# LayerNorm by halves, ten late rotation products in three places (6, 3, 1), six rotation products in the blocks

**Profiler page.** The page is one execution under the profiler, slowest core; times in us unless marked ns, Lnnn a source line. Parts: engine busy times, 40 slices in busy tenths (PEclk is TensorE's granted clock), DMA queues, the critical chain, the costliest instruction groups (busy, mean ns, idle before and its releaser), DMA issues. The chain is left out here.

```text
span 393.7 us, 5887 instructions; the slowest of 8 cores (384.8 to 393.7 us)
## 1 busy us (share of the span) xinstructions
PE 338.1 (86%) x2060; PEld 275.8 (70%) x2060; DVE 271.6 (69%) x461; ACT 198.9 (51%) x368; POOL 151.1 (38%) x203
## 2 busy tenths in 40 slices
PE   1468799999999999999769697966598699999994
PEld 1458677777777677788548694645473699999993
DVE  2468986899799967996996335999746445344324
ACT  2455465459533664367435467323345475566531
POOL 3256253213231213133646345762103067555640
PEclk9959899999999999998988699867599898999999
DMA  6990331050000370007000160000299536554201
GB/s 188 321 303 37 107 73 14 0 161 0 1 2 0 107 215 0 2 0 109 0 0 1 28 216 8 7 0 2 52 304 383 195 103 220 161 163 130 57 0 53
DMA packets 21444, 36.65 MB, mean 93 GB/s; under 512 B 4648, under 2 KB 6440, under 8 KB 20904
## 3 DMA queue, kind: packets, MB, share of 16 engines
q1 hardware_dynamic: 19016, 34.42, 27.8%
q0 software_dynamic: 2400, 1.87, 3.0%
HBM read 32.67 MB, written 4.92 MB: 95 GB/s over the span
## 5 line engine op out<-in xcount | busy, mean ns | idle before, releaser
L1060 PE MATMUL pj<-xt_hi,w_hi 128*128 128x256 f32 (+4 forms) x240 | 93.2, 388 | 15.0 <-ACT dt_heads L657 6.9
L1062 PE MATMUL pj<-xt_hi,w_lo 128*128 128x256 f32 (+4 forms) x240 | 84.5, 352 | 0.0
L1061 PE MATMUL pj<-xt_lo,w_hi 128*128 128x256 f32 (+4 forms) x240 | 84.3, 351 | 0.0
L1060 PEld LDWEIGHTS pj<-xt_hi,w_hi 128*128 128x128 f32 (+1 forms) x240 | 48.5, 202 | 24.3 <-issue 14.3
L619 ACT ACTIVATE raw<-pj 128x512 f32<-128x512 f32 (+1 forms) x46 | 23.5, 510 | 64.4 <-PE pj L1062 64.1
L1061 PEld LDWEIGHTS pj<-xt_lo,w_hi 128*128 128x128 f32 (+1 forms) x240 | 48.6, 203 | 8.3 <-issue 3.7
L1062 PEld LDWEIGHTS pj<-xt_hi,w_lo 128*128 128x128 f32 (+1 forms) x240 | 48.2, 201 | 5.8
L831 DVE SCALAR_TENSOR_TENSOR even_blocks<-raw,scan_vectors,even_blocks 128x256 f32<-128x256 f32 (+1 forms) x84 | 47.0, 623 | 0.2
L464 POOL COPY halo<-raw 128x3 f32<-128x3 f32 x46 | 14.0, 306 | 68.4 <-ACT odd_blocks L620 41.7
L831 DVE SCALAR_TENSOR_TENSOR odd_blocks<-raw,scan_vectors,odd_blocks 128x512 f32<-128x512 f32 x54 | 38.4, 774 | 0.1
L1653 PE MATMUL gu_ps<-xt_hi,gu_w_hi 128*128 128x256 f32 x128 | 36.7, 287 | 0.9 <-DVE xt_lo L1570 0.9
(11 more groups left out here) (232 smaller groups left out, 747.7 us busy)
## 6 DMA issues: line engine op xcount, KB each, us to landing
gu_w_raw<-in_w_gate SPq DMA_DIRECT2D x16, 256.0 KB, 3.8
gu_w_raw<-in_w_up SPq DMA_DIRECT2D x16, 256.0 KB, 4.0
dn_w_raw<-rotated_dram SPq DMA_DIRECT2D x16, 256.0 KB, 2.7
u_tiles<-in_u SPq DMA_DIRECT2D x3, 1024.0 KB, 10.7
odd_blocks<-in_w_in SPq DMA_DIRECT2D x10, 256.0 KB, 11.3
odd_blocks<-in_w_out SPq DMA_DIRECT2D x2, 1024.0 KB, 8.2
odd_blocks<-in_w_down SPq DMA_DIRECT2D x8, 256.0 KB, 7.9
rotated_dram<-odd_blocks SPq DMA_DIRECT2D x8, 256.0 KB, 2.9
```

The source lines that it names most:

```text
L1060: nc.tensor.matmul(dst, w_hi[:, n, k, 0:m], hi[:, k], start=(k == 0), stop=False)
L1061: nc.tensor.matmul(dst, w_hi[:, n, k, 0:m], lo[:, k], start=False, stop=False)
L1062: ins = nc.tensor.matmul(dst, w_lo[:, n, k, 0:m], hi[:, k], start=False, stop=(k == KD - 1))
```

**Old kernel.**

| what | us |
|---|---|
| median of 3 runs | 392.61 (390.74 to 392.77) |
| the profiled execution's own time | 395.51 |
| span of its slowest core, core 4 (all cores 384.8 to 393.7) | 393.7 |
| TensorE busy, mean granted clock of core 4 | 338.1 (86%), 0.919 |
| VectorE, ScalarE, GpSimd busy | 271.6, 198.9, 151.1 |
| first output product starts, last ends | 282.16, 295.4 |
| `x1` starts (waits for the late loads) | 297.39 |
| Hadamard products of the LayerNorm's result start, end | 307.94, 313.5 |
| gate and up products of step 0 start | 314.43 |
| TensorE busy in 60 to 160, and in 316 to 394 | 100.0 of 100, 72.7 of 78 |

**Computes.**

```python
x = x + mamba_block(layernorm(x))          # D_INNER 1024, state 128, conv 4
    # ... y = chunked_scan(...) + x * D;  yg = y * silu(z)
    # yn = yg * rsqrt(mean(yg * yg) + EPS) * norm_weight;  return yn @ out_proj_w.T
x = x + ffn(layernorm(x))
    # x = fwht(x * SU_ug) / 64               (512 wide)
    # x = silu(x @ W_gate.T * ...) * (x @ W_up.T * ...)      (2048 wide)
    # x = fwht(x * SU_dp) / 64               (2048 wide)
    # return x @ W_down.T * (Wscale_dp * 64)
```

**Change tried.** Two rotation products move from the blocks to the late ones: six in the blocks, at other slots (one in block 3), and ten late. The last four tiles of the output projection run first for tokens 0 to 127 and then for tokens 128 to 255, and the LayerNorm runs for each of the halves in turn. The late products stand in three places of TensorE's program: six between the transposes of the two halves, three behind the second transposes, and one, into a bank of the down products, behind the Hadamard products. ScalarE's copies are placed to match. All ten late loads are issued ahead of the gate and up weights, of which two steps went ahead of them before.

```diff
 ROT_CHUNKS = 2
-ROT_ROWS = 4
+ROT_ROWS = 3
 EARLY = ROT_CHUNKS * ROT_ROWS
...
 LOW = P // NI
-ROT_SLOTS = {slot: n for n, slot in enumerate([(1, i) for i in (1, 3, 5, 7, 9)] + [(2, i) for i in (1, 5, 9)])}
+ROT_SLOTS = {slot: n for n, slot in enumerate([(1, i) for i in (3, 7)] + [(2, i) for i in (1, 3, 7)] + [(3, 3)])}
 assert len(ROT_SLOTS) == EARLY
...
         rot = [m[:].rearrange("p t c -> p (t c)").rearrange("p (b c) -> p b c", c=DM) for m in (z, rot_mem)]
-        assert ROT_ROWS * DM == TI * OWN
+        assert ROT_ROWS * DM <= TI * OWN
         same_low = sb("same_low", [P, LOW])
...
             def load_rot(c):
-                sp.dma_start(rot[c], wd[:, c * ROT_ROWS:(c + 1) * ROT_ROWS]).then_inc(rot_in[c], 16)
+                sp.dma_start(rot[c][:, 0:ROT_ROWS], wd[:, c * ROT_ROWS:(c + 1) * ROT_ROWS]).then_inc(rot_in[c], 16)
 
...
                 sp.wait_ge(rot_done, ROT_ROWS * (c + 1))
-                sp.dma_start(ro[:, c * ROT_ROWS:(c + 1) * ROT_ROWS], rot[c]).then_inc(rot_out, 16)
+                sp.dma_start(ro[:, c * ROT_ROWS:(c + 1) * ROT_ROWS], rot[c][:, 0:ROT_ROWS]).then_inc(rot_out, 16)
 
...
 
+        def late_bank(n):
+            return (gu_ps[0], gu_ps[1], dn_ps[0], dn_ps[1])[n % 2 + 2 * (n == LATE - 1)]
+
         def sign(i, k):
...
             wd, ro = (w.rearrange("(p b) c -> p b c", b=NI) for w in (w_down, rotd))
-            for e in range(2):
-                load_gu(sp, e)
             for n in range(LATE):
                 sp.dma_start(spare[:, n, :], wd[:, EARLY + n, :]).then_inc(residual_and_late_in, 16)
-            for e in range(2, GU_RAW):
+            for e in range(GU_RAW):
                 load_gu(sp, e)
...
 
-            pool.wait_ge(var_ready, OT)
-            nc.gpsimd.tensor_scalar(ve[:], mv[:, :, 1], EPS, None, ALU.add).then_inc(root_step, 1)
-            pool.wait_ge(root_step, 1)
-            nc.gpsimd.tensor_tensor(rs[:], ve[:], neg_half[:], ALU.pow).then_inc(rs_ready, 1)
+            for i in range(OT):
+                pool.wait_ge(root_step, i + 1)
+                nc.gpsimd.tensor_tensor(rs[:, i:i + 1], ve[:, i:i + 1], neg_half[:, i:i + 1], ALU.pow).then_inc(rs_ready, 1)
+            pool.wait_ge(xn_done, OT)
             for e in range(NI):
...
 
-                    act.wait_ge(out_done, TI)
+                    act.wait_ge(out_done, TI - YR + OT)
                 act.wait_ge(dn_in[n % DN_RAW], 16 * (n // DN_RAW + 1))
...
             high_weights(1)
-            for n in range(LATE):
+
+            def take_late(n):
                 act.wait_ge(late_ps, n + 1)
-                nc.scalar.activation(spare[:, n, :], gu_ps[n % 2][:], ACT.Copy).then_inc(late_done, 1)
+                nc.scalar.activation(spare[:, n, :], late_bank(n)[:], ACT.Copy).then_inc(late_done, 1)
+
+            for n in range(LATE - 4):
+                take_late(n)
             for k in range(KD):
...
                                      scale=su_ug[:, k:k + 1]).then_inc(xt_hi_done, 1)
+            take_late(LATE - 4)
+            take_late(LATE - 3)
+            take_late(LATE - 2)
             for o in range(KD):
...
                 nc.scalar.activation(xh_hi[:, o, :], hr_ps[o % 2][:, 0:OWN], ACT.Copy).then_inc(xh_hi_done, 1)
+            take_late(LATE - 1)
             high_weights(2)
...
                     chain.inc(nc.vector.tensor_scalar(wsc, wsc, float(INTER) ** -0.5, None, ALU.mult))
-            dve.wait_ge(out_done, TI)
             dve.wait_ge(g_rs_done, 1)
             dve.wait_ge(residual_and_late_in, 16 * (1 + LATE))
-            for i in range(OT):
+
+            def norm(i):
+                dve.wait_ge(out_done, TI - YR + 1 + i)
                 nc.vector.scalar_tensor_tensor(x1[:, i, :], o_ps[i][:], g_rs[:, i:i + 1], x1[:, i, :], ALU.mult, ALU.add)\
                     .then_inc(x1_done, 1)
-            for i in range(OT):
                 dve.wait_ge(x1_done, i + 1)
-                chain.inc(nc.vector.bn_stats(stats[:, i, :], x1[:, i, :]))
-            for i in range(OT):
-                chain.wait(dve, OT - 1 - i)
+                chain.link(dve, nc.vector.bn_stats(stats[:, i, :], x1[:, i, :]))
                 nc.vector.bn_aggr(mv[:, i, :], stats[:, i, :]).then_inc(var_ready, 1)
-            dve.wait_ge(rs_ready, 1)
-            dve.wait_ge(var_ready, OT)
-            for i in range(OT):
+                dve.wait_ge(var_ready, i + 1)
+                nc.vector.tensor_scalar(ve[:, i:i + 1], mv[:, i, 1:2], EPS, None, ALU.add).then_inc(root_step, 1)
+
+            def apply(i):
+                dve.wait_ge(rs_ready, i + 1)
+                dve.wait_ge(var_ready, i + 1)
                 nc.vector.tensor_scalar(xn[:, i, :], x1[:, i, :], mv[:, i, 0:1], rs[:, i:i + 1], ALU.subtract, ALU.mult)\
                     .then_inc(xn_done, 1)
+
+            norm(0)
+            apply(0)
+            norm(1)
+            apply(1)
 
...
         def _(pe):
-            def out_tile(t):
+            def out_half(t, i):
                 wo_hi, wo_lo = (w[:, out_slot(t)].rearrange("p k m -> p (k m)") for w in (w_hi, w_lo))
                 pe.wait_ge(lo_done, t + 1)
-                for i in range(OT):
-                    tok = slice(i * P, (i + 1) * P)
-                    hi, lo = yg_hi[:, t % YR, tok], yg_lo[:, t % YR, tok]
-                    nc.tensor.matmul(o_ps[i][:], hi, wo_hi, start=(t == 0), stop=False)
-                    nc.tensor.matmul(o_ps[i][:], hi, wo_lo, start=False, stop=False)
-                    ins = nc.tensor.matmul(o_ps[i][:], lo, wo_hi, start=False, stop=(t == TI - 1))
-                ins.then_inc(out_done, 1)
-
-            for t in range(TI):
-                if t == TI - 1:
-
-                    pe.wait_ge(ones_set, 2)
-                    pe.wait_ge(sq_summed, TI)
-                    for i in range(OT):
-                        ins = nc.tensor.matmul(n_ps[:, i:i + 1], sqa[:, i * P:(i + 1) * P], ones[:], start=True, stop=True)
-                    ins.then_inc(norm_ps, 1)
-                out_tile(t)
-            pe.wait_ge(residual_and_late_in, 16 * (1 + LATE))
-            for n in range(LATE):
-                if n >= 2:
-                    pe.wait_ge(late_done, n - 1)
-                nc.tensor.matmul(gu_ps[n % 2][:], tile_had[:], spare[:, n, :], start=True, stop=True).then_inc(late_ps, 1)
-            pe.wait_ge(xn_done, OT)
-            for k in range(KD):
-                for i in range(OT):
+                tok = slice(i * P, (i + 1) * P)
+                hi, lo = yg_hi[:, t % YR, tok], yg_lo[:, t % YR, tok]
+                nc.tensor.matmul(o_ps[i][:], hi, wo_hi, start=(t == 0), stop=False)
+                nc.tensor.matmul(o_ps[i][:], hi, wo_lo, start=False, stop=False)
+                return nc.tensor.matmul(o_ps[i][:], lo, wo_hi, start=False, stop=(t == TI - 1))
+
+            def transpose_half(i):
+                pe.wait_ge(xn_done, i + 1)
+                for k in range(KD):
                     c0 = k % 2 * OWN + i * P
                     ins = nc.tensor.transpose(xt_ps[k // 2][:, c0:c0 + P], xn[:, i, k * P:(k + 1) * P], ident[:])
-                if k % 2:
-                    ins.then_inc(xnt_ps, 1)
+                    if i == OT - 1 and k % 2:
+                        ins.then_inc(xnt_ps, 1)
+
+            for t in range(TI - YR):
+                for i in range(OT):
+                    ins = out_half(t, i)
+                ins.then_inc(out_done, 1)
+            for i in range(OT):
+                for t in range(TI - YR, TI):
+                    if i == 0 and t == TI - 1:
+
+                        pe.wait_ge(ones_set, 2)
+                        pe.wait_ge(sq_summed, TI)
+                        for h in range(OT):
+                            ins = nc.tensor.matmul(n_ps[:, h:h + 1], sqa[:, h * P:(h + 1) * P], ones[:], start=True, stop=True)
+                        ins.then_inc(norm_ps, 1)
+                    ins = out_half(t, i)
+                ins.then_inc(out_done, 1)
+            transpose_half(0)
+            pe.wait_ge(residual_and_late_in, 16 * (1 + LATE))
+
+            def late_rotate(n):
+                if n == LATE - 1:
+                    pe.wait_ge(x1_done, OT)
+                elif n >= 2:
+                    pe.wait_ge(late_done, n - 1)
+                nc.tensor.matmul(late_bank(n)[:], tile_had[:], spare[:, n, :], start=True, stop=True).then_inc(late_ps, 1)
+
+            for n in range(LATE - 4):
+                late_rotate(n)
+            transpose_half(1)
+            for n in range(LATE - 4, LATE - 1):
+                late_rotate(n)
             pe.wait_ge(consts_set, 2)
...
                 ins.then_inc(xh_ps, 1)
+            late_rotate(LATE - 1)
             pe.wait_ge(xh_lo_done, KD)
...
                 if e == 0:
-                    pe.wait_ge(late_done, LATE)
+                    pe.wait_ge(late_done, LATE - 1)
                 if e >= 2:
...
                 if n == 0:
-                    pe.wait_ge(x1_done, OT)
+                    pe.wait_ge(late_done, LATE)
```

**Forecast.** The prediction took TensorE to bound the kernel before and after the change. Its terms, -2.0 + 0.5 + 4.4 + 0.5 = +3.4 us, gave 396.0 us, 8 times in 10 between 391.8 and 399.5.

**Outcome.** The edit cost 1.8% of the run time.

| | before | after the change |
|---|---|---|
| median, us | 392.69 (390.74 to 392.90, 4 runs) | 400.18 (398.0 to 407.46, 4 runs) |
| ratio, 95% interval | | 1.0183 (1.0122 to 1.0245) |
| profiled execution, its own time, us | 395.51 | 398.0 |
| span of its slowest core, us | 393.7 (core 4) | 396.2 (core 1) |

What follows compares the result with a forecast made beforehand.

Steps and rivals of the forecast that it cites:

- Two products fewer in the blocks: In the blocks: two rotation products removed from TensorE's path, worth 2.0 us, all of it on the path.
- The LayerNorm and its products: Around the LayerNorm: little gained by halves or earlier loads, late products delay the Hadamard products; +0.5 us, between -2 and +3.
- the clock might hold with fewer gaps: Around the LayerNorm: fewer TensorE gaps may keep the clock up and give back the Hadamard products' 1.5 us later start.
- The wait: Before step 0's first Silu: ScalarE's first down copy waits for late down weights, so TensorE stands for 4.4 us.
- A clock that falls after it: Behind TensorE's stand for the first Silu's result: its clock may fall, put at +0.5 us.

**Why the prediction was right in its way and wrong in its size.**

The prediction said slower by 3.4 us, at 396.0, between 391.8 and 399.5. The measured median is 400.18 us, just outside the range; by the ratio the change costs 7.2 us (4.8 to 9.6), over twice the forecast.

The main cause is the one that it named: one late product placed behind the Hadamard products. Its store and the read-back of the down weights then end 7.3 us behind the start of step 0's gate products (318.4 against 311.1 on the slowest core), and ScalarE's program has the copy of those weights ahead of the first Silu. ScalarE stood for 5.67 us, and the time from the first gate product to the first transform went from 5.9 to 11.3 us on the mean of the cores. With the first two of these copies put behind the second Silu, and nothing else changed, that time was 6.5 us, and the kernel took as long as the kernel before (ratio 0.9996, 0.9918 to 1.0075). With the product moved ahead of the Hadamard products instead, it was 5.9, and the kernel again took as long (0.9996, 0.9939 to 1.0053). With the last late product moved behind the Hadamard products in the old kernel, and nothing else, the wait was there in full (11.3 us), and the kernel took 397.2 us in its lowest run against 391.6 to 393.7 of before. The Trainium skill, "PSUM — Partial Sum Buffer", section "Engine vs sequencer instructions", says that ScalarE's queue is strictly first in, first out; the 5.67 us in which ScalarE did nothing, while the gate products were made and then stood ready, agree with that.

Step by step:

- *Two products fewer in the blocks, -2.0 us.* Right. The stretch of the blocks went from 128.0 to 126.0 us.
- *The LayerNorm and its products, +0.5 us, between -2 and +3.* Inside its bounds on the mean of the cores: from the start of the output projection to the first gate product 32.9 became 32.6 us. With eight late products instead of ten it was 30.1, so the halves, the new order of the loads and the three places together gave back 2.8 us, and two more late products with their loads took 2.5 of it. That the clock might hold with fewer gaps was right at the Hadamard products: from their start to the first gate product it was 1.00 on every core, where seven of eight had 0.72 to 0.75, and this stretch went from 6.4 to 5.5 us with one product more in it. It was wrong ahead of them on the slowest core, where the LayerNorm waited for the late loads: TensorE was idle for 4.4 us, and the next six late products took 7.9 us at a clock of 0.61, against 5.5 at 1.00 on a core whose loads were there in time.
- *The wait, +4.4 us.* The mechanism was right and the size too small: the first transform came 5.4 us later. The prediction took 2.8 us from the last copy to the read-back, as it was in the kernel before; it was 3.9, all of it the landing of the last store, and the read-back took 2.6 us against the 2.7 that was used. In the packets of this store the last eight of 128 begin when a 16 KB load of instructions ends, on every core; with the product moved forward no such load falls into its store, which then lands after 2.0 us. So about 1.9 of the 5.4 us are this meeting (an estimate, 3.9 less 2.0; no run takes the load of instructions away). The Trainium skill, "DMA: Bandwidth & Descriptors", section "Anatomy of one DMA — SWDGE (gpsimd) path", has a fit for DMAs that GpSimd issues, about 2 us fixed plus the bytes at 436 GB/s; for 256 KB that is an estimate of 2.6 us. The read-back here, which SP issues, agrees with it (2.64 us), the stores do not (2.0 us alone, 3.92 us with the load of instructions).
- *A clock that falls after it, +0.5 us.* Too small. The granted clock of the slowest core was 0.56 over the 5 us behind the wait, and 1.00 in the same stretch with the product moved forward. From the first transform to the first down product the change took 5.1 us on the mean of the cores; the kernel before and the one with the product moved forward both took 3.4. That is 1.7 us, and to the end it is 1.7 too (73.5 against 71.8 with the product moved forward). The profiled execution of the kernel before took 74.1 us to the end, but 15 to 34 us of it on every core were at a clock of 0.81, and none in that of the change.

The step that failed is the size of the wait with the clock behind it. They were put at 4.9 us together and measured 7.1 (5.4 and 1.7): the last store was priced 1.1 us too low and the clock 1.2. The path of the wait was as the prediction had it.

What stays open is the rest of the sum. By the traces it is 7.1 - 2.0 - 0.3 = 4.8 us, the lower end of the measured 4.8 to 9.6; the other 2.4 us of the 7.2 stand in no stage of these traces. The kernels without the wait do not settle what the rest of the change is worth: each has a cost of its own (step 0 is 0.7 us longer with the copies put later; the stretch ahead of the gate products 1.4 us longer with the product moved forward), and the intervals of both ratios hold the 0.996 that was expected of the rest. With the LayerNorm waiting for its own input alone and not for the late loads, the slowest core's time from the output projection to the first gate product fell from 36.5 to 33.8 us, but the times (ratios 1.011 and 1.0029 to the kernel before, their intervals 0.994 to 1.028 and 0.996 to 1.010) do not tell the two kernels apart.

**What to carry to other kernels.**

When a piece of work is moved behind a busy stage, follow its result to the first instruction that waits for it, in the order of that engine's program: here a copy that nothing needed for two more steps stood ahead of the one instruction that everything needed. Price the moved work at both ends, what leaves one place and what it costs at the other, and do it on the slowest core. A price read at one place need not hold at another: the same store took 2.0 us in one place and 3.9 in another, where it met a load of instructions. A weight that has to go through DRAM is best waited for as late in the engine's program as its reader allows.

**What the runs showed of the hardware.**

A store of 256 KB to DRAM landed 2.0 to 2.1 us after its issue on all eight cores when the tenth product was moved ahead of the Hadamard products. Behind them the last store took 3.1 to 4.4 us on all 48 cores traced, 3.92 on the slowest core of the change: each time a 16 KB load of instructions was in flight, and the last eight of the store's 128 packets began when it ended. The read-back of the same size took 2.64 us there, and 3.32 in the old kernel with one product moved. In the kernel before, where the eight stores were issued about 0.9 us apart, their median was 2.9 us. TensorE's clock fell behind idle times of 4.4 and 5.2 us (0.61 and 0.56 of full speed over the following 5 to 6 us, so for most of that at the 1.2 GHz level) and stayed at 1.00 behind one of 0.9 us.
